# Graph network, two layers: VectorE adds the first-hop bias of graph 0 ahead of layer 0's statistics

**Profile.** One profiled execution on the slowest core, in us unless ns is written; L12 is line 12 of the kernel. 1 busy time (PEld: TensorE's weight loads), 2 busy tenths in 40 slices (PEclk: granted clock), 3 DMA queues, 4 the chain that ended last, 5 costly groups with the idle time before them and its releaser, 6 DMA issues. The chain is left out here.

```text
span 628.4 us, 16449 instructions
## 1 busy us (share of the span) xinstructions
PE 614.3 (98%) x4034; PEld 567.2 (90%) x4034; DVE 537.3 (86%) x2120; ACT 520.5 (83%) x1221; POOL 305.2 (49%) x718
## 2 busy tenths in 40 slices
PE   8899999999999999999999999999999999999995
PEld 7799999999999999999999999999999999999874
DVE  4788998988888888898898888898898898898874
ACT  4888888888888888888888888888888888888662
POOL 3665455454554554554554544455455445544230
PEclk9999999999999999999999999999999999999999
DMA  6224343333333334334334333334334334333211
GB/s 192 85 53 103 85 113 101 86 111 100 92 103 109 85 101 109 84 101 109 84 101 109 84 100 109 93 92 109 95 89 109 101 84 110 101 84 94 70 41 52
DMA packets 114469, 60.19 MB, mean 96 GB/s; under 512 B 56015, under 2 KB 114446, under 8 KB 114446
## 3 DMA queue, kind: packets, MB, share of 16 engines
q1 hardware_dynamic: 114446, 59.93, 36.0%
HBM read 42.87 MB, written 16.84 MB: 95 GB/s over the span
## 5 line engine op out<-in xcount | busy, mean ns | idle before, releaser
L1060 PE MATMUL DD<-w_hi,h_hi 128*128 128x512 f32 x256 | 107.4, 420 | 0.4 <-DVE hb L864 0.2
L1060 PE MATMUL DD<-w_lo,h_hi 128*128 128x512 f32 x256 | 100.5, 392 | 0.0
L436 POOL TENSOR_TENSOR p_lo<-p2s,p_hi 128x512 fp32r<-128x512 f32 x64 | 76.8, 1200 | 47.0 <-ACT p_hi L595 47.0
L1060 PE MATMUL A<-w_hi,h_hi 128*128 128x384 f32 x256 | 91.6, 358 | 0.0
L1060 PE MATMUL A<-w_lo,h_hi 128*128 128x384 f32 x256 | 86.1, 336 | 0.0
L1064 PE MATMUL DD<-w_hi,h_lo 128*128 128x512 f32 x256 | 79.3, 391 | 0.0
L1073 PE MATMUL T<-ident,xn 128*128 128x128 f32 x512 | 77.2, 273 | 0.7 <-ACT xn L530 0.7
L404 POOL TENSOR_TENSOR var<-mv,eps_c 128x2 f32<-128x2 f32 x64 | 12.8, 200 | 133.2 <-DVE mv L779 133.2
L1060 PE MATMUL CC<-w_hi,h_hi 128*128 128x258 f32 x256 | 72.4, 304 | 0.6 <-DVE h_lo L791 0.6
L521 ACT ACTIVATE xn<-xs,nmr,rstd 128x256 f32<-128x256 f32 x128 | 69.7, 594 | 1.3 <-POOL nmr L397 1.3
L530 ACT ACTIVATE xn<-x1s,nmr,rstd 128x256 f32<-128x256 f32 x128 | 69.5, 590 | 1.5 <-POOL nmr L415 1.5
(11 more groups left out here) (116 smaller groups left out, 1913.1 us busy)
## 6 DMA issues: line engine op xcount, KB each, us to landing
xs<-x_dram SPq DMA_DIRECT2D x64, 256.0 KB, 2.9
adjs<-adj_dram SPq DMA_DIRECT2D x64, 256.0 KB, 2.7
out_dram<-ys SPq DMA_DIRECT2D x64, 256.0 KB, 2.2
sj<-sj_dram SPq DMA_DIRECT2D x60, 128.0 KB, 3.1
sj_row<-p2s SPq DMA_DIRECT2D x120, 0.5 KB, 2.4
wrow<-wcol SPq DMA_DIRECT2D x118, 0.5 KB, 2.0
wsm<-wprob SPq DMA_DIRECT2D x118, 0.5 KB, 2.0
sj_dram<-sj_row SPq DMA_DIRECT2D x60, 1.0 KB
```

Source lines behind the costliest of these rows:

```text
L436: pool.tensor_tensor(out=p2_lo[:, r], in0=p2s[:, r, :, 0:D], in1=p2_hi[:, r].bitcast(F32), op=ALU.subtract).then_inc(p2_lo_ready, 1)
L1060: nc.tensor.matmul(out_, h_hi[:, c, g], w[:, c], start=(c == 0 and n == 0), stop=False)
```

**Old kernel.**

- time, median of 3 runs: 631.07 us (630.4 to 631.1)
- profiled execution: 630.25 us, span 628.4 us
- TensorE matmuls busy: 614.3 us, 98%
- VectorE busy: 537.3 us, 86%
- ScalarE busy: 520.5 us, 83%
- GpSimd busy: 305.2 us, 49%
- granted TensorE clock, mean: 0.999
- VectorE's wait for the exponentials ahead of the edge maximum, 50 to 560 us: 24.2 us in 54 waits
- layer 1, same step as below: statistics end, then the moments begin: 302.66, 302.80

**Reference program.**

```python
def _L0_gnn_ref(x, adj_matrix, W_qk, W_v):
    qk = jnp.einsum('bnd,ed->bne', x, W_qk)
    q, k = jnp.split(qk, 2, axis=-1)
    v = jnp.einsum('bnd,ed->bne', x, W_v)
    inv_scale = 1.0 / ATT_DIM ** 0.5
    scores = jnp.einsum('bnd,bmd->bnm', q, k) * inv_scale
    w = jnp.sum(scores * adj_matrix, axis=-1, keepdims=True)
    w = jax.nn.softmax(w, axis=1)
    return w * v

def _L1_gnn_ref(X, A, Wv, bv, aw, ab, Wk, bk):
    Xw = X @ Wv + bv
    sj = Xw @ aw[:d, 0]
    si = Xw @ aw[d:, 0]
    e = jax.nn.leaky_relu(sj[:, None, :] + si[:, :, None] + ab[0], negative_slope=0.2)
    alpha_matrix = A * jnp.exp(e)
    transition = alpha_matrix / (jnp.sum(alpha_matrix, axis=-1, keepdims=True) + 1e-12)
    H = jnp.zeros(X.shape[:-1] + (d,), dtype=X.dtype)
    Xk = X
    for k in range(Wk.shape[0]):
        H = H + Xk @ Wk[k] + bk[k]
        Xk = jnp.einsum('bij,bjd->bid', transition, Xk)
    return jax.nn.relu(H)

h = jnp.maximum(_layernorm(x, axis=-1), 0.0)
x = x + _L0_gnn_ref(h, adj, L0_gnn_W_qk, L0_gnn_W_v)
h = jnp.maximum(_layernorm(x, axis=-1), 0.0)
x = x + _L1_gnn_ref(h, adj, ...)
```

**Modification.** In VectorE's step the addition of the bias to graph 0 is issued ahead of the two statistics instructions of layer 0, where it stood between them and the moments. The additions in fill and drain stay where they are, and no other engine's program changes.

```diff
                 score_bias(p.at(-1))
                 split_u(p.at(-5))
                 softmax(p.at(-1))
+                add_bias(p.at(-5), 0)
                 statistics0(p.at(2))
-                add_bias(p.at(-5), 0)
                 moments0(p.at(2))
                 row_norm(p.at(-4))
                 add_bias(p.at(-5), 1)
```

**Forecast.** TensorE, busy 98% of the span, was taken to set the pace in 57 loop steps. A loss of 0.12 us a step, 57 x 0.12 = 6.8 us, led to a forecast of 637.5 us, between 631.5 and 641.5.

**Outcome.** Run time went up by 2.4%.

The changed kernel takes 646.56 us (median of 4 runs, 646.0 to 647.59) against 631.09 us for the kernel before on the same chip: a ratio of 1.0244, 95% interval 1.0222 to 1.0266. It is slower by 15.5 us, or 15.5 / 57 = 0.27 us in each of the 57 steps. The profiled execution has a span of 644.9 us against 628.4 us, at a granted TensorE clock of 0.999 in both.

What follows compares the result with a forecast made beforehand.

Steps and rivals of the forecast that it cites:

- VectorE cannot use the earlier place, because the first hop ends later: VectorE, graph 0's bias: moved ahead, it waits from 306.51 to about 307.08 for the hop ending at 307.05, statistics behind it.
- VectorE's reciprocal and ScalarE's scaling of the transition matrix come later: Reciprocal to end near 308.78 instead of 308.01; the 0.69 us scaling, started at 308.37 before, to end near 309.51.
- The scaling, late by way of the reciprocal, holds the transposition back by 0.12 us a step: TensorE: transposition's weights load at 309.56 instead of 309.41; 0.12 us a step taken, 57 x 0.12 = 6.8 us lost.
- VectorE catches up before the next step: VectorE's idle time of about 0.6 us a step, mostly ahead of the edge maximum, keeps the delay from growing.
- A win of 0.05 us a step from the earlier bias: TensorE's weight load released by graph 0's bias at 307.64 may come some 0.05 us sooner; at best 57 x 0.05 = 2.9 us.

**Why the prediction was wrong.**

The main cause: the added wait on VectorE made h1_lo late, the instruction that computes the low half of the layer-1 rows (line 791). TensorE's transposition of the transition matrix must wait for h1_lo, since both use the PSUM tile T1 (line 1164). With the one edit that issues h1_lo ahead of graph 1's bias, the changed kernel took 631.77 us instead of 646.56 us; the kernel before takes 630.54 us on that chip. With h1_lo issued behind the output row instead of ahead of it, and nothing else changed, the kernel before took 653.22 us. The third weight, directly behind the transposition, waits for h1_lo as well, to read it (line 1152). No run took one of these two waits away alone, so it is not shown that another PSUM tile for the transposition would bring the loss back.

- **VectorE cannot use the earlier place, because the first hop ends later: right.** The prediction had a wait of 306.51 to 307.08; the changed kernel waited 26.1 us in 54 steps, 0.48 us each. VectorE runs its instructions in the order of issue, so the statistics, which have no wait of their own from 50 to 570 us, stood behind it: they began at 306.26, right behind the bias that began at 305.92. The Trainium skill states this order (PSUM — Partial Sum Buffer, section "Engine vs sequencer instructions": the queues of ScalarE, VectorE and GpSimd are strictly first in, first out), and the trace agrees. With the row norm put inside the wait the kernel took 631.36 us, so the wait is where the loss begins.
- **VectorE's reciprocal and ScalarE's scaling of the transition matrix come later: right, and the size came out by two misses that cancel.** From the end of the first hop to the end of the scaling, 2.46 us were forecast (307.05 to 309.51); it was 305.53 + 0.28 = 305.81 to 308.27, 2.46 us. But the bias began 305.92 - 305.81 = 0.11 us behind the hop instead of 0.03, and from there to the end of the reciprocal it took 307.55 - 305.92 = 1.63 us instead of 1.70.
- **The scaling, late by way of the reciprocal, holds the transposition back by 0.12 us a step: this step failed.** The transposition has another release. The weights loaded at 308.57, 0.30 us behind the scaling's end but 0.11 us behind that of h1_lo. The prediction followed one of the two waits that stand ahead of that transposition and left out the other, which had little room: before, VectorE's 0.69 us for h1_lo that started at 308.51 ended at 309.20, for a load at 309.41. Pushed back by VectorE's delay, it became the one that ends last. With the reciprocal issued early and the scaling on time the kernel still took 649.0 us; with h1_lo early and the scaling late, 631.77 us. The scaling's delay, less what the earlier bias gives, thus costs about 631.77 - 630.54 = 1.2 us, within the noise (ratio 0.9999 to 1.0039), where 6.8 us were forecast. One reason is that a late load of weights is not yet a late matmul: in that run the load did follow the scaling and came 0.07 us later than before (2.79 us behind the start of the hop's last matmul against 2.72, means), but the transposition's matmul began no later (2.80 us against 2.83). The direction came out right because both releases stand behind the same wait, not because the one that was followed decides.
- **The size.** Behind the end of the hop h1_lo ended 0.48 us later than before (2.65 us against 2.17, means of 50 and 52 steps from 60 to 545 us). Before, the load came 0.26 us behind it and now 0.11 us, so 0.15 us of that was room. The load had begun 0.11 us ahead of its matmul and now begins 0.03 us ahead, which takes off another 0.08 us. That leaves 0.25 us; TensorE's stretch from the hop's last matmul to the transposition grew by 0.24 us (2.833 to 3.075 us), and the times give 15.5 / 57 = 0.27 us. The forecast's own sum is off by a little as well: 631.07 + 6.8 is 637.9 us, not 637.5.
- **VectorE catches up before the next step: right.** It still waited 18.4 us in 54 steps for the exponentials ahead of the edge maximum (24.2 us before), so the delay did not pile up.
- **A win of 0.05 us a step from the earlier bias: there, and lost again.** The first weights that the bias releases began 0.89 us behind the start of the hop's last matmul, against 0.96 us before (means). At the transposition nothing is left of it, even where the loss is undone: with h1_lo early that began 2.80 us behind the hop's last matmul and with the row norm in the wait 2.82 us, against 2.83 us. Those two kernels took 631.77 and 631.36 us against 630.54 us, no faster than before within their intervals.

**What to carry to other kernels.**

An instruction moved ahead to a place where its input is not there yet turns into a wait for everything behind it on that engine; sum the delay for each instruction behind it that another engine waits for, not for one. Ahead of each use on the engine that sets the pace, list all waits in the code, those for a shared buffer to be read out as well as those for data, and take the one with the least room. If an instruction has to wait, put work with ready inputs in front of it: the row norm there gave back 15 us of 15.5 us.

**What was not expected of the hardware.**

A wait takes away the early start of the weights. Before, the transposition's weights loaded at 309.41 and its matmul began at 309.52, so 0.11 us of the load ran under the adjacency product (0.10 to 0.12 us in 52 steps); where it had to wait the two began at 308.57 and 308.61 (0.03 to 0.04 us apart in 50 steps). So about 0.08 us of such a wait cost nothing: with the row norm in VectorE's wait the load came 0.06 us later than before (2.78 us behind the start of the hop's last matmul against 2.72, means), and the time was the same within the noise. The Trainium skill tells of weight loads that overlap matmuls in flight (PSUM — Partial Sum Buffer, section "Engine vs sequencer instructions"); the 0.11 us of before agree.

The profile can also name a release that does not decide. In the changed kernel it put 11.3 us of the idle time ahead of the transposition's weight loads down to the scaling, and 6.8 us ahead of its matmuls to h1_lo; moving the scaling ahead brought none of it back (649.0 us against 646.56), and moving h1_lo ahead brought back nearly all (631.77 us).
